# Attention block: every second score tile seeded by a matmul instead of a ScalarE copy

## The chip, the cores and the metric

The kernel runs on one NeuronCore of one Trainium2 chip. The metric is the time of one execution on the device in microseconds (us); lower is better. Each version is run several times and the median is given. A profile records one execution: the engines are PE (TensorE), DVE (VectorE), ACT (ScalarE), POOL (GpSimd) and SP (SyncE, which here only issues DMAs). PEld is the part of TensorE that loads weights, beside the matmuls.

## The reference

Input `x` is (4, 512, 48, 48) in float32: batch 4, 512 channels, 2304 positions. Everything is float32.

```python
mean, var = xg.mean(axis=(2, 3)), xg.var(axis=(2, 3))      # 32 groups of 16 channels
xn  = (xg - mean) * rsqrt(var + 1e-5) * gn_w + gn_b
qkv = einsum('oc,bct->bot', qkv_w, xn) + qkv_b             # 8 heads of 64 channels
weight = softmax(einsum('bct,bcs->bts', q * s, k * s))     # s*s = 1/8, 2304 x 2304 per head
a    = einsum('bts,bcs->bct', weight, v)
hout = einsum('oc,bct->bot', proj_w, a) + proj_b
return xn + hout
```

## The kernel before

**Tiling.** A batch is worked off as 4 pairs of heads (one head in partitions 0 to 63, one in 64 to 127). For each pair the 2304 queries form 6 blocks of `N` = 384, and the 2304 keys 18 tiles of 128. One *step* is one key tile against one query block of both heads, so a block has 18 steps, a pair 108 and a batch 432 (`BSTEPS`). Two steps form a *slot* (`GS` = 2): 9 slots to a block, 54 to a pair, 216 to a batch, 864 in all.

**A step.** The score tile of a step lies in PSUM, `scores[:, s % 2]`, 128 keys by 2 x 384 queries: even steps use slot 0 of it, odd steps slot 1. It is made of four terms. The first is the *seed*: minus the largest score of each query over a sample of products, the same value in all 128 partitions. ACT copies it from `seeds` into PSUM (`seed`, L784 to L795). On top of it PE accumulates three products (`make_scores`, L566 to L577), each as two matmuls of 64 rows, one for each head: k_hi x q_hi, k_lo x q_hi and k_hi x q_lo, where hi and lo are the two parts of a float32 number as float32r. The banks are opened once by `open_banks`, and the products are always issued with `start=False`, so that they add to what ACT wrote. Then ACT takes the exponential into `probs`, a ring of 8 steps (`exponentials`, L769), POOL adds it to the denominator `denom` (L1132, one add per step but for the first of a block), and PE multiplies it with the values into `oacc` (`make_pv`, L587).

**The row maxima.** 24 steps ahead (`AHEAD`), PE makes a *unit* per step: 128 queries against 256 or 512 keys (`UNIT_KEYS`, in turns), two matmuls into `aux_banks` (`max_unit`, L540). There is a single buffer for it: each unit waits until DVE has reduced the one before (`unit_max`, L893). When a block's 18 units are done, DVE negates and transposes the maxima, and SP sends them to DRAM and back into `seeds` (`send_max`, L372).

**The other work of PE.** Projections of q, k and v for what comes next are pieces of about 2.7 us each, cut into quarters: 18 of them per pair, in `pool_bank`. In the first three pairs of a batch (*inner* pairs) three of them are spread over each block's nine slots, with quarters 2, 2, 0, 1, 1, 2, 1, 1, 2 (`SPREAD`). In the last pair they stand whole in the slots named by `LAST_OWN_Q`, `LAST_NEXT_K`, `LAST_NEXT_Q` and `LAST_NEXT_V`; there DVE also takes the statistics of the next batch, and ACT normalizes its input, one item every second step from step `NORM_AT`. When a piece is full, ACT writes its high part or its values (`behind`, L797), and for q and k DVE writes the low part (`low_part`, L887), which frees `pool_bank`. The sum of the denominators of a block (`finish`, L557) also goes through `pool_bank`, after slot 2 of the next block, and DVE takes it up in four operations (`take_recip`, L972) in slots 3 and 4.

**Order.** All of it is one fixed order per engine. In each slot PE does: unit, scores of the even step, scores of the odd step, unit, quarters of a projection, the two value products of the slot before. ACT does: two exponentials, two seeds (of the next slot), then what lies behind a finished piece. DVE does: the reduction of each unit, and in the first half of the *next* slot, after its first reduction, the low part of a piece that was finished in this one (`low_parts`, L1028 to L1049). After a batch's last pair comes the output projection (`projection`, L657).

Of the kernel before, what the change touches and what calls it, by code (L numbers as in the profile page):

```python
# [5 lines left out]
def attention_block_program(nc, x, gn_w, gn_b, wqkv_t, bqk, bv, wproj_t, bproj, att, out):  # L6
# [38 lines left out]

    AHEAD = KT + 6

    UNIT_KEYS = (256, 512)
    EARLY_Q = 2
    PROBS_PRIMED = AHEAD + 1  # L50

# [12 lines left out]
    COEF_AT = (PAIRS - 1) * (T // 128) * (T // N) // GS + COEF_SLOT  # L64

# [105 lines left out]
    with ExitStack() as ctx:  # L171
# [32 lines left out]
        neg_max = sb("neg_max", [128, 32])  # L204
# [151 lines left out]
        def _(sp):  # L356
# [15 lines left out]
            def send_max(n, blk):  # L372


                par = blk % 2
                sp.wait_ge(neg_ready, n + 1)
                for i in range(4):
                    sp.dma_start(neg_rows[:, 32 * i:32 * (i + 1)],
                                 neg_cols[32 * i:32 * i + 2 * QT, :]).then_inc(neg_out, 16)
                sp.wait_ge(neg_out, 64 * (n + 1))  # L380
                if n >= 2:
                    sp.wait_ge(seeded, PRIMED + KT * (n - 1))
                sp.dma_start(seeds[par][:, :], neg_rows.rearrange("r q -> (r q)").partition_broadcast(128))\
                  .then_inc(seeds_in[par], 16)

            def put_block(b, blk):
# [119 lines left out]
        def _(pe):  # L506
# [58 lines left out]

            def make_scores(s, b):  # L566

                blk, kt = s // KT, s % KT
                par, queries = blk // CH % 2, chunk(blk % CH)
                keys = slice(kt * 128, (kt + 1) * 128)  # L570
                slot = scores[:, s % 2, :, 0:N]
                pe.wait_ge(seeded, PRIMED + BSTEPS * b + s + 1)
                for n, (ks, qs) in enumerate(((k_hi[par], q_hi), (k_lo[par], q_hi), (k_hi[par], q_lo))):
                    for e in range(2):
                        last = mm(slot[:, e, :], ks[head(e), keys], qs[head(e), queries],  # L575
                                  start=False, stop=(n == 2), skip_group_check=True)
                last.then_inc(scores_full, 1)  # L577

            def open_banks():

                for slot in range(2):
                    for e in range(2):
                        last = mm(scores[:, slot, e, 0:N], k_hi[0][head(e), 0:128], q_hi[head(e), chunk(0)],  # L583
                                  start=True, stop=True)
                last.then_inc(banks_opened, 1)

            def make_pv(s, b, last):  # L587
# [92 lines left out]
                                ins.then_inc(proj_full, 1)  # L680

            pe.sem_inc(pv_done, PRIMED)
            pe.wait_ge(consts_made, 4)
            units = 0
            for key in FIRST:
                kind, i, j = key
# [42 lines left out]
        def _(act):  # L729
# [54 lines left out]
            def seed(s, b, since=None):  # L784

                blk = s // KT
                if s % KT < 2:
                    act.wait_ge(seeds_in[blk % 2], 16 * (BLOCKS // 2 * b + blk // 2 + 1))
                if s < 2:
                    act.wait_ge(banks_opened, 1)  # L790
                    act.wait_ge(proj_saved, since)
                else:
                    act.wait_ge(probs_ready, PROBS_PRIMED + BSTEPS * b + s - 1)
                a(scores[:, s % 2, :, 0:N], seeds[blk % 2][:, :].rearrange("p (e n) -> p e n", n=N),  # L794
                  ACT.Copy).then_inc(seeded, 1)  # L795

            def behind(key, b, last):  # L797
# [11 lines left out]
            def stream(b, last):  # L809
                before, after = PLANS[last]  # L810
                for i in range(PAIRS * SLOTS):
                    for s in range(GS * i, GS * i + GS):
                        exponentials(s, b)
                    for s in range(GS * i + 2, min(GS * i + 4, BSTEPS)):
                        seed(s, b)
                    for key in completed(before[i]):
                        behind(key, b, last)
                    if i and i % BLOCK_SLOTS == 0:
                        save_o(b, i // BLOCK_SLOTS - 1)
                    for key in completed(after[i]):  # L820
                        behind(key, b, last)
                    for s in range(GS * i, GS * i + GS):
                        if s in NORM_STEPS and not last:
                            if NORM_STEPS[s] == 0:
                                wait_full(act, use(b, last, ("q", PAIRS - 1, CH - 1)))
                            normalize(NORM_STEPS[s], b + 1)
                    n = i - (PAIRS - 1) * SLOTS - SPLIT_AT
                    if 0 <= n < CT:
                        att_high(b, 0, slice(n, n + 1))
                save_o(b, BLOCKS - 1)  # L830

            def projection(b, last):

                att_high(b, 1)
                act.wait_ge(res_coefs_ready, b + 1)
                for n in range(PJ):
                    act.wait_ge(proj_full, PJ * b + n + 1)
                    if n >= 8:
                        act.wait_ge(out_ready, PRIMED + PJ * b + n - 7)
                    else:  # L840
                        act.wait_ge(added, PRIMED + ADDS * BLOCKS * (b + 1) - (RING - 1 - n // 2))
                    a(proj_sb[:, n % 8, :], scores[:, n // 2 % 2, n % 2, 0:N], ACT.Identity,  # L842
                      bias=res_b[:, n % CT:n % CT + 1]).then_inc(proj_saved, 1)
                    if n % CT == CT - 1 and n // CT + 2 < CH:
                        att_high(b, n // CT + 2)
                    if n == PJ - 3 and not last:
                        seed(0, b + 1, PRIMED + PJ * b + n + 1)
                    if n == PJ - 1 and not last:
                        seed(1, b + 1, PRIMED + PJ * b + n + 1)

            act.sem_inc(probs_ready, PROBS_PRIMED)
            for s in (o_saved, proj_saved, seeded):
# [19 lines left out]
                stream(b, last)  # L872
                projection(b, last)

            act.wait_ge(consts_made, 4)
            for s in range(2):
                seed(s, 0, PRIMED)
            for b in range(B):
                batch(b, b == B - 1)

# [2 lines left out]
        def _(dve):  # L883
# [16 lines left out]
            def negate_max(j, n, sent):  # L900

                dve.wait_ge(aux_done, n)
                v.tensor_reduce(neg_max[:, 0:2 * QT].rearrange("p (e t) -> p e t", t=QT),
                                maxima[:, :, QT * j:QT * (j + 1), :], AX.X, ALU.max, negate=True)\
                    .then_inc(negated, 1)
                if sent is None:
                    dve.wait_ge(negated, 1)
                else:
                    dve.wait_ge(negated, sent + 1)
                    dve.wait_ge(neg_out, 64 * sent)  # L910
                v.transpose(neg_cols[:, :], neg_max[:, :]).then_inc(neg_ready, 1)

            def take_stats(n, k):

# [110 lines left out]
                elif kind == "groupvar":  # L1025
                    group_variance(u)

            def low_parts(items):  # L1028
                return [key for key in completed(items) if key[0] in "qk"]

            def stream(b, last):
                before, _ = PLANS[last]
                for i in range(PAIRS * SLOTS + 1):
                    for s in range(GS * i, min(GS * i + GS, BSTEPS)):
                        unit_of_step(s, b, last)
                        if s % GS == 0 and i:
                            for key in low_parts(before[i - 1]):
                                behind(key, b, last)
                        for blk, piece in PIECES_AT.get(s, ()):
                            take_recip(b, blk, use(b, last, ("finish", blk // CH, blk % CH)), piece)  # L1040
                        if s in STATS_STEPS and not last:
# [8 lines left out]
                    if i == COEF_AT and not last:  # L1050
# [24 lines left out]
            v.memset(neg_max[:, :], 0.0).then_inc(consts_made, 1)  # L1075
# [114 lines left out]
```

## Time and profile before

| | |
|---|---|
| runs, median (lowest to highest) | 3874.93 us (3873.26 to 3875.47) |
| the profiled execution, its own time | 3873.26 us |
| its span, first to last instruction | 3871.6 us |
| PE, PEld busy | 3758.3 us (97%), 2297.4 us (59%) |
| ACT busy | 2879.6 us (74%) |
| POOL busy | 3001.5 us (78%) |
| DVE busy | 2220.4 us (57%) |

Busy time is the union of an engine's instructions. Consecutive matmuls overlap in the record (each lasts longer than the distance to the next), so PE's pace is read from the distance between starts in the timeline. The clock of TensorE was granted at 0.993 of full speed over the span.

### The profile page before, as it was taken

To read this page: it belongs to the slowest core of one execution; us is meant where nothing else is said; L and a number is where in the kernel's file an instruction comes from. 1 tells how busy PE (TensorE), PEld (TensorE's weight loads), DVE (VectorE), ACT (ScalarE), POOL (GpSimd) and SP (SyncE) were. 2 spreads that over 40 slices of the span, in tenths; PEclk is the share of its full clock that TensorE was granted. 3 is DMA by queue.
4 is the path that set the end of the run, shared out by engine and by line. 5 is a ranking of instruction groups with operands and counts; after the bars stand their busy time and mean duration, and the time that the engine had idled before them with its cause. 6 is when DMAs were issued, how large, how long until landed. Compare 5 with 4: busy or idle time off the path is not lost. (4 is left out here: it accounts for less than half of the span.)

```text
span 3871.6 us, 74532 instructions
## 1 busy us (share of the span) xinstructions
PE 3758.3 (97%) x30004; PEld 2297.4 (59%) x30004; DVE 2220.4 (57%) x2820; ACT 2879.6 (74%) x4037; POOL 3001.5 (78%) x1639
## 2 busy tenths in 40 slices
PE   6999999999999999999999999999999999999998
PEld 3565565646756565565675656556567565656546
DVE  4555556564555555566555565566555655555553
ACT  2777777787677777778757777777876777777785
POOL 0788888886488888887748888888774888888894
PEclk9999999999999999999999999999999999999999
DMA  2000000131400000012140000002214000000014
GB/s 78 14 23 25 16 23 25 37 85 49 139 20 18 23 22 21 20 57 78 37 142 19 22 22 16 25 19 79 72 31 132 22 19 23 20 20 19 20 36 135
DMA packets 133673, 165.02 MB, mean 43 GB/s; under 512 B 61648, under 2 KB 110800, under 8 KB 132816
## 3 DMA queue, kind: packets, MB, share of 16 engines
q1 hardware_dynamic: 133328, 160.26, 13.4%
q8 instruction: 237, 3.88, 0.4%
q14 instruction: 108, 0.88, 0.1%
HBM read 122.17 MB, written 38.04 MB: 41 GB/s over the span
## 5 line engine op out<-in xcount | busy, mean ns | idle before, releaser
L1132 POOL TENSOR_TENSOR denom<-denom,probs 128x768 f32<-128x768 f32 x1536 | 2825.3, 1839 | 502.4 <-ACT probs L781 310.7
L897 DVE TENSOR_REDUCE maxima<-aux_banks 128x2 f32<-128x512 f32 x1728 | 1656.2, 958 | 1444.6 <-PE aux_banks L545 1410.1
L781 ACT ACTIVATE probs<-scores 128x768 f32<-128x768 f32 x1728 | 1308.9, 809 | 694.1 <-PE scores L575 690.4
L794 ACT ACTIVATE scores<-seeds 128x768 f32<-128x768 f32 x1728 | 1339.7, 820 | 13.7 <-PE scores L583 10.2
L596 PE MATMUL oacc<-probs,vals 128*64 128x384 f32 x6912 | 1284.8, 491 | 0.0
L596 PEld LDWEIGHTS oacc<-probs,vals 128*64 128x64 f32 x6912 | 492.3, 137 | 502.8 <-issue 315.2
L545 PE MATMUL aux_banks<-k_hi,q_hi 64*128 64x512 f32 (+1 forms) x3456 | 696.0, 398 | 42.3 <-DVE maxima L897 35.1
L545 PEld LDWEIGHTS aux_banks<-k_hi,q_hi 64*128 64x128 f32 x3456 | 324.3, 184 | 636.6 <-issue 440.9
L575 PE MATMUL scores<-q_hi,k_hi 64*128 64x384 f32 x3456 | 604.2, 345 | 13.7 <-ACT scores L794 13.7
L575 PE MATMUL scores<-q_lo,k_hi 64*128 64x384 f32 x3456 | 589.0, 336 | 0.0
L575 PE MATMUL scores<-q_hi,k_lo 64*128 64x384 f32 x3456 | 588.7, 336 | 0.0
L1129 POOL TENSOR_TENSOR denom<-probs 128x768 f32<-128x768 f32 x96 | 175.5, 1828 | 317.1 <-ACT probs L781 317.1
L575 PEld LDWEIGHTS scores<-q_hi,k_hi 64*128 64x128 f32 x3456 | 327.4, 186 | 51.7 <-ACT scores L794 46.7
L575 PEld LDWEIGHTS scores<-q_lo,k_hi 64*128 64x128 f32 x3456 | 327.8, 185 | 0.0
L575 PEld LDWEIGHTS scores<-q_hi,k_lo 64*128 64x128 f32 x3456 | 327.8, 186 | 0.0
L523 PE MATMUL pool_bank<-xn,wq 128*64 128x384 f32 x1504 | 292.4, 503 | 7.3
L535 PE MATMUL pool_bank<-wv,xn 128*64 128x128 f32 x4416 | 287.9, 277 | 3.7
L523 PE MATMUL pool_bank<-xn,wk 128*64 128x384 f32 x1456 | 281.4, 499 | 8.1
L535 PEld LDWEIGHTS pool_bank<-wv,xn 128*64 128x64 f32 x4416 | 237.9, 137 | 57.8 <-issue 57.6
L523 PEld LDWEIGHTS pool_bank<-xn,wq 128*64 128x64 f32 x1504 | 95.4, 136 | 118.8 <-issue 101.9
L523 PEld LDWEIGHTS pool_bank<-xn,wk 128*64 128x64 f32 x1456 | 92.2, 136 | 115.1 <-issue 96.8
L842 ACT ACTIVATE probs<-scores,small 128x384 f32<-128x384 f32 x96 | 55.4, 580 | 126.3 <-PE scores L676 100.6
(91 smaller groups left out, 1554.1 us busy)
## 6 DMA issues: line engine op xcount, KB each, us to landing
seeds<-neg_rows SPq DMA_DIRECT2D x96, 384.0 KB, 3.5
xtile<-x SPq DMA_DIRECT2D x72, 384.0 KB, 3.1
att<-o_norm SPq DMA_DIRECT2D x96, 192.0 KB, 1.9
probs<-x SPq DMA_DIRECT2D x24, 768.0 KB, 4.9
out<-probs SPq DMA_DIRECT2D x24, 768.0 KB, 6.8
xtile<-att SPq DMA_DIRECT2D x12, 768.0 KB, 4.6
att_raw<-att SPq DMA_DIRECT2D x12, 768.0 KB, 7.0
neg_rows<-neg_cols SPq DMA_DIRECT2D x384, 0.8 KB
```

The source lines that it names most:

```text
L523: last = mm(to[head(e), 0:N], w[:, k, head(e)], xn[:, k, chunk(c)], start=(k == 0), stop=(k == CT - 1))
L535: last = mm(to[head(half), i * 128:(i + 1) * 128], xn[:, k, t0:t0 + D], wv[:, k, :], start=(k == 0), stop=(k == CT - 1))
L545: last = mm(aux_banks[:, e, 0:UNIT_KEYS[kc % 2]], q_hi[head(e), qt * 128:(qt + 1) * 128], k_hi[p % 2][head(e), unit_keys(kc)], start=True, ...
L575: last = mm(slot[:, e, :], ks[head(e), keys], qs[head(e), queries], start=False, stop=(n == 2), skip_group_check=True)
L596: ins = mm(oacc[head(e), 0:N], vals[p % 2][:, kt, head(e)], prob(s)[:, e * N:(e + 1) * N], start=(kt == 0), stop=(kt == KT - 1))
L781: a(prob(s).rearrange("p (h n) -> p h n", n=N), scores[:, s % 2, :, 0:N], ACT.Exp, scale=SCALE).then_inc(probs_ready, 1)
L794: a(scores[:, s % 2, :, 0:N], seeds[blk % 2][:, :].rearrange("p (e n) -> p e n", n=N), ACT.Copy).then_inc(seeded, 1)
L842: a(proj_sb[:, n % 8, :], scores[:, n // 2 % 2, n % 2, 0:N], ACT.Identity, bias=res_b[:, n % CT:n % CT + 1]).then_inc(proj_saved, 1)
L897: v.tensor_reduce(maxima[:, :, qt, kc], aux_banks[:, :, 0:UNIT_KEYS[kc % 2]], AX.X, ALU.max)\
L1129: gp.tensor_tensor(acc, prob(s - 1), prob(s), ALU.add).then_inc(added, 1)
L1132: gp.tensor_tensor(acc, acc, prob(s), ALU.add).then_inc(added, 1)
```

## The change

1. **Seeds.** ACT copies the seed for even steps only. For odd steps PE makes it: two more matmuls with 64 rows (one for each head), stationary operand `shares`, filled with 1/64, moving operand the 384 columns of `seeds` of that head, with `start=True`. The sum over 64 equal rows times 1/64 gives the seed. `seeds` and `neg_max` become float32r. `make_scores` for an odd step waits for the exponential of the step two before (which ACT's seed did), and in the second step of a block for `seeds`. `open_banks` opens two banks instead of four, and ACT's second seed at the start of a batch goes away.
2. **Units.** `UNIT_KEYS` from (256, 512) to (320, 448): the same 768 keys in a slot.
3. **Low parts.** DVE writes the low part in the slot in which the piece is finished, after its second reduction, not in the next slot after the first one.
4. **Last pair.** Five of the six k pieces and one q piece stand 1 to 3 slots earlier, the group variance one slot earlier (14), the coefficients three slots earlier (15), and the normalization begins at step 33 instead of 39.

```diff
-    UNIT_KEYS = (256, 512)
+    UNIT_KEYS = (320, 448)
-    LAST_NEXT_K = (24, 25, 27, 28, 31, 32)
-    LAST_NEXT_Q = (33, 34)
+    LAST_NEXT_K = (21, 22, 25, 26, 28, 30)
+    LAST_NEXT_Q = (32, 34)
-    MEAN_SLOT, VAR_SLOT, COEF_SLOT = 13, 15, 18
-    NORM_AT, NORM_EVERY = 39, 2
+    MEAN_SLOT, VAR_SLOT, COEF_SLOT = 13, 14, 15
+    NORM_AT, NORM_EVERY = 33, 2
...
-        seeds = [sb(f"seeds{i}", [128, 2 * N]) for i in range(2)]
+        seeds = [sb(f"seeds{i}", [128, 2 * N], fp32r) for i in range(2)]
+        shares = sb("shares", [128, 128], fp32r)
...
                 if n >= 2:
-                    sp.wait_ge(seeded, PRIMED + KT * (n - 1))
+                    sp.wait_ge(seeded, PRIMED + KT // 2 * (n - 1))
+                    sp.wait_ge(probs_ready, PROBS_PRIMED + KT * (n - 1))
...
-                pe.wait_ge(seeded, PRIMED + BSTEPS * b + s + 1)
+                if s % 2 == 0:
+                    pe.wait_ge(seeded, PRIMED + BSTEPS // 2 * b + s // 2 + 1)
+                else:
+                    if s >= 2:
+                        pe.wait_ge(probs_ready, PROBS_PRIMED + BSTEPS * b + s - 1)
+                    if kt == 1:
+                        pe.wait_ge(seeds_in[blk % 2], 16 * (BLOCKS // 2 * b + blk // 2 + 1))
+                    for e in range(2):
+                        mm(slot[:, e, :], shares[head(e), :], seeds[blk % 2][head(e), e * N:(e + 1) * N],
+                           start=True, stop=False)
...
-                    for s in range(GS * i + 2, min(GS * i + 4, BSTEPS)):
-                        seed(s, b)
+                    if GS * i + 2 < BSTEPS:
+                        seed(GS * i + 2, b)
...
-                    if n == PJ - 1 and not last:
-                        seed(1, b + 1, PRIMED + PJ * b + n + 1)
...
             def stream(b, last):
                 before, _ = PLANS[last]
-                for i in range(PAIRS * SLOTS + 1):
-                    for s in range(GS * i, min(GS * i + GS, BSTEPS)):
+                for i in range(PAIRS * SLOTS):
+                    for s in range(GS * i, GS * i + GS):
                         unit_of_step(s, b, last)
-                        if s % GS == 0 and i:
-                            for key in low_parts(before[i - 1]):
-                                behind(key, b, last)
...
-                    if i == PAIRS * SLOTS:
-                        for key in low_parts(before[i - 1]):
-                            behind(key, b, last)
-                    else:
-                        for key in completed(before[i]):
-                            if key[0] not in "qk":
-                                behind(key, b, last)
+                    for key in completed(before[i]):
+                        behind(key, b, last)
...
+            v.memset(shares[:, :].bitcast(fp32), 1.0 / D).then_inc(consts_made, 1)
```

## Rows read from the trace of the kernel before

**Rows 1.** The page: busy time by engine, and granted TensorE clock in 40 slices
```profile
PE 3758.3 (97%) x30004; PEld 2297.4 (59%) x30004; DVE 2220.4 (57%) x2820; ACT 2879.6 (74%) x4037; POOL 3001.5 (78%) x1639
...
PEclk9999999999999999999999999999999999999999
```

**Rows 2.** Windows: a typical inner pair, and the sum over all 12 inner pairs
```profile
539.20:758.60 219.40, 217.93 (x1803) 129.99 (x1803) 127.82 (x156) 170.62 (x240) 187.15 (x103) 1.00 0.07 21
...
sum 2632.50, PE 2612.67 PEld 1556.71 DVE 1529.06 ACT 2048.89 POOL 2238.47; mean PE 217.72 PEld 129.73 DVE 127.42 ACT 170.74 POOL 186.54
```

**Rows 3.** Groups of instructions, shapes apart: busy us, mean ns, idle before and releaser
```profile
L794 ACT ACTIVATE scores<-seeds 128x768 f32<-128x768 f32 x1728 | 1339.7, 820 | 13.7 <-PE scores L583 10.2 <-DMA seeds<-neg_rows 2.9
...
L897 DVE TENSOR_REDUCE maxima<-aux_banks 128x2 f32<-128x1024 f32 x864 | 1059.3, 1226 | 372.0 <-PE aux_banks L545 338.9
L575 PE MATMUL scores<-q_hi,k_hi 64*128 64x384 f32 x3456 | 604.2, 345 | 13.7 <-ACT scores L794 13.7
L897 DVE TENSOR_REDUCE maxima<-aux_banks 128x2 f32<-128x512 f32 x864 | 596.9, 691 | 1072.6 <-PE aux_banks L545 1071.2
```

**Rows 4.** Timeline of PE, first slot of a block in an inner pair (start us, us)
```profile
575.66 0.34 PE L575 MATMUL scores<-q_hi,k_hi 64*128 64x384 f32 x2
...
576.19 0.34 PE L575 MATMUL scores<-q_hi,k_hi 64*128 64x384 f32 x2
...
576.71 0.40 PE L545 MATMUL aux_banks<-k_hi,q_hi 64*128 64x512 f32 x2
577.23 1.51 PE L523 MATMUL pool_bank<-xn,wq 128*64 128x384 f32 x8
```

**Rows 5.** Timeline of all engines, slots 2 to 6 of the block before
```profile
548.70 1.51 ACT L781 ACTIVATE probs<-scores 128x768 f32<-128x768 f32 x2 [0.90 <-PE scores L575]
...
552.62 0.40 PE L545 MATMUL aux_banks<-k_hi,q_hi 64*128 64x512 f32 x2
...
553.11 0.87 PE L523 MATMUL pool_bank<-xn,wq 128*64 128x384 f32 x4
...
556.47 0.40 PE L545 MATMUL aux_banks<-k_hi,q_hi 64*128 64x512 f32 x2
556.80 0.87 PE L523 MATMUL pool_bank<-xn,wq 128*64 128x384 f32 x4
...
558.06 1.66 DVE L995 TENSOR_TENSOR o_norm<-o_raw,recip 128x384 f32<-128x384 f32 x1
...
559.11 0.34 PE L575 MATMUL scores<-q_hi,k_hi 64*128 64x384 f32 x2
559.63 0.68 DVE L897 TENSOR_REDUCE maxima<-aux_banks 128x2 f32<-128x512 f32 x1
...
560.37 0.49 PE L545 MATMUL aux_banks<-k_hi,q_hi 64*128 64x512 f32 x2
...
564.56 0.61 DVE L890 SCALAR_TENSOR_TENSOR q_lo<-pool_bank,bias_q,q_hi 128x384 fp32r<-128x384 f32 x1
...
564.82 0.40 PE L545 MATMUL aux_banks<-k_hi,q_hi 64*128 64x512 f32 x2
564.83 0.35 SPq L383 DMA_DIRECT2D seeds<-neg_rows  x1
...
565.32 0.87 PE L523 MATMUL pool_bank<-xn,wq 128*64 128x384 f32 x4
```

**Rows 6.** Timeline, slots without projection work, last pair of the last batch
```profile
3651.66 0.34 PE L575 MATMUL scores<-q_hi,k_hi 64*128 64x384 f32 x2
...
3652.26 0.44 PE L575 MATMUL scores<-q_hi,k_hi 64*128 64x384 f32 x2
...
3654.89 0.34 PE L575 MATMUL scores<-q_hi,k_hi 64*128 64x384 f32 x2
```

**Rows 7.** Windows: last pair of the last batch; third block of a last pair
```profile
3608.80:3823.40 214.60, 197.99 (x1397) 107.97 (x1395) 107.01 (x127) 170.04 (x235) 190.26 (x103) 0.98 0.09 27
...
1785.00:1826.40 41.40, 37.84 (x256) 20.29 (x254) 25.42 (x34) 33.69 (x46) 30.26 (x17) 0.92 0.27 82
```

More of the change, by code:

```diff
@@ L57, in attention_block_program @@
     LAST_OWN_Q = (0, 1, 3, 4)
-    LAST_NEXT_K = (24, 25, 27, 28, 31, 32)
-    LAST_NEXT_Q = (33, 34)
+    LAST_NEXT_K = (21, 22, 25, 26, 28, 30)
+    LAST_NEXT_Q = (32, 34)
     LAST_NEXT_V = (35, 36, 37, 39, 40, 41)
     STATS_AT, STATS_EVERY = 1, 2
-    MEAN_SLOT, VAR_SLOT, COEF_SLOT = 13, 15, 18
-    NORM_AT, NORM_EVERY = 39, 2
-    COEF_AT = (PAIRS - 1) * (T // 128) * (T // N) // GS + COEF_SLOT
+    MEAN_SLOT, VAR_SLOT, COEF_SLOT = 13, 14, 15
+    NORM_AT, NORM_EVERY = 33, 2
     SPLIT_AT = 43
@@ L203, in attention_block_program @@
         maxima = sb("maxima", [128, 2, KT, CH])
-        neg_max = sb("neg_max", [128, 32])
+        neg_max = sb("neg_max", [128, 32], fp32r)
         neg_cols = sb("neg_cols", [128, 32])
@@ L381, in send_max @@
                 if n >= 2:
-                    sp.wait_ge(seeded, PRIMED + KT * (n - 1))
-                sp.dma_start(seeds[par][:, :], neg_rows.rearrange("r q -> (r q)").partition_broadcast(128))\
+                    sp.wait_ge(seeded, PRIMED + KT // 2 * (n - 1))
+                    sp.wait_ge(probs_ready, PROBS_PRIMED + KT * (n - 1))
+                sp.dma_start(seeds[par][:, :].bitcast(fp32), neg_rows.rearrange("r q -> (r q)").partition_broadcast(128))\
                   .then_inc(seeds_in[par], 16)
@@ L575, in make_scores @@
                         last = mm(slot[:, e, :], ks[head(e), keys], qs[head(e), queries],
-                                  start=False, stop=(n == 2), skip_group_check=True)
+                                  start=False, stop=(n == 2), skip_group_check=(s % 2 == 0))
                 last.then_inc(scores_full, 1)
             def open_banks():
[L581 to L584, printed above, removed]
+                for e in range(2):
+                    last = mm(scores[:, 0, e, 0:N], k_hi[0][head(e), 0:128], q_hi[head(e), chunk(0)],
+                              start=True, stop=True)
                 last.then_inc(banks_opened, 1)
@@ L682, in _ @@
             pe.sem_inc(pv_done, PRIMED)
-            pe.wait_ge(consts_made, 4)
+            pe.wait_ge(consts_made, 5)
             units = 0
@@ L793, in seed @@
                     act.wait_ge(probs_ready, PROBS_PRIMED + BSTEPS * b + s - 1)
-                a(scores[:, s % 2, :, 0:N], seeds[blk % 2][:, :].rearrange("p (e n) -> p e n", n=N),
+                a(scores[:, 0, :, 0:N], seeds[blk % 2][:, :].bitcast(fp32).rearrange("p (e n) -> p e n", n=N),
                   ACT.Copy).then_inc(seeded, 1)
@@ L873, in batch @@
                 projection(b, last)
-            act.wait_ge(consts_made, 4)
-            for s in range(2):
-                seed(s, 0, PRIMED)
+            act.wait_ge(consts_made, 5)
+            seed(0, 0, PRIMED)
             for b in range(B):
@@ L910, in negate_max @@
                     dve.wait_ge(neg_out, 64 * sent)
-                v.transpose(neg_cols[:, :], neg_max[:, :]).then_inc(neg_ready, 1)
+                v.transpose(neg_cols[:, :], neg_max[:, :].bitcast(fp32)).then_inc(neg_ready, 1)
             def take_stats(n, k):
@@ L1042, in stream @@
                             take_stats(STATS_STEPS[s], b + 1)
-                    if i == PAIRS * SLOTS:
-                        for key in low_parts(before[i - 1]):
-                            behind(key, b, last)
-                    else:
-                        for key in completed(before[i]):
-                            if key[0] not in "qk":
-                                behind(key, b, last)
-                    if i == COEF_AT and not last:
+                    for key in completed(before[i]):
+                        behind(key, b, last)
+                    if i == (PAIRS - 1) * SLOTS + COEF_SLOT and not last:
                         coefs(b + 1)
@@ L1074, in _ @@
             v.memset(ones[:, :], 1.0).then_inc(consts_made, 1)
-            v.memset(neg_max[:, :], 0.0).then_inc(consts_made, 1)
+            v.memset(neg_max[:, :].bitcast(fp32), 0.0).then_inc(consts_made, 1)
+            v.memset(shares[:, :].bitcast(fp32), 1.0 / D).then_inc(consts_made, 1)
             for n in range(XITEMS):
```

2 lines of the change are left out of this document (removed).

## The prediction

> **What bounds the kernel now.** I read the page first, for the one engine that is full. PE is busy 97% of the span, POOL 78%, ACT 74%, DVE 57%, and the clock row is full speed in every slice [rows 1]. A busy PE need not be one at its peak, so the next view is the windows by stage. The 12 inner pairs are 2632.5 of the 3871.6 us, and PE is busy in 2612.7 of them; POOL has 2238.5, ACT 2048.9 [rows 2]. Then the timeline, for PE's pace. Six pairs of score matmuls lie between 575.66 and 576.71, 0.175 us a pair, with no hole, at full clock [rows 4]. A matmul of 384 columns at 2.4 GHz is 0.160 us, so the two heads of a pair run side by side, and little but streaming is left in the 0.175. What is left to win in an inner pair are short waits of PE that the busy share hides, because the records of matmuls overlap. From the unit to the projection behind it takes 0.33 us where nothing is waited for (556.47 to 556.80), but 0.52 in slot 0 of a block (576.71 to 577.23), 0.49 in slot 3 (552.62 to 553.11) and 0.50 in slot 6 (564.82 to 565.32). In slot 5 the second unit starts 1.26 us behind the scores (559.11 to 560.37) where 1.05 is the plain distance, and its matmul is 0.09 longer than usual [rows 4, 5]. So PE is the bound, and nearly all of its time is work. ACT has slack: its exponential of an inner slot follows 0.90 us of idle [rows 5].
>
> **Seeds: what is added on PE.** 864 odd steps get one more pair of 64-row matmuls of 384 columns. The trace has no such matmul with `shares`, but it has the same form 10,368 times (L575, in three groups like the one of [rows 3]), in the same place between other scores. From above I bound its price by the measured spacing with the exposed start of a matmul that waited (0.44 instead of 0.34, [rows 6]), 0.275 us, and from below by 384 columns at 2.4 GHz, 0.160. I take 0.175 [rows 4], as nothing in the steady stream makes it wait. In all that is 864 x 0.175 = 151 us of PE work, 113 of it in the 648 inner slots.
>
> The Trainium skill (TensorE: Matmul & The Clock Gate, section "Back-to-back issue gap") gives a warm distance of N/2.4 + 2.5 ns for a matmul by itself. By that the pair would be an estimated 162.5 ns and the addition 140 us instead of 151. The row is taken.
>
> **Seeds: what is removed on ACT.** 864 of 1728 copies at 0.820 us [rows 3], 708 us of issued work. In an inner slot this buys nothing by itself, for ACT is idle there already. Where there is no projection piece it does buy something: the second scores start 0.60 us behind the first (3651.66 to 3652.26) where three pairs are 0.525, and the first matmul is 0.10 longer, because ACT's second seed is late [rows 6]. Such a slot is 3.23 us (3651.66 to 3654.89). The wait of about 0.17 goes, the seed pair of 0.175 comes: no change in these slots.
>
> **New waits of the seed matmul.** It needs the exponential of the step two before. That is the second of two which end at 550.21 (548.70 + 1.51), and the odd step that would want it starts three pairs (0.525) ahead of the unit at 552.62, at 552.10 [rows 5]: covered by 1.9 us. If the cover were gone, PE would stand with value products and units behind it, and DVE and POOL behind these. In the second step of a block it needs `seeds`, issued at 564.83 for the block that starts at 575.66 [rows 4, 5]: 10.8 us ahead. SP's added wait is on exponentials a block old. All three cost nothing.
>
> **Units 320 and 448.** PE streams 768 columns a slot as before: nothing. DVE's reductions go by length, 1226 - 691 ns for 512 more elements [rows 3], so they become 0.82 and 1.09 us instead of 0.69 and 1.23. The first gets 0.13 longer, but the second unit also comes 0.175 later, so the shorter slack does not bind. Nothing.
>
> **Low parts at once.** DVE's low part stands at 564.56 behind the first reduction of slot 6, and PE's next piece waits for the bank that it frees [rows 5]. Written one half slot earlier it is done before. That removes 0.17 us in slot 6 and 0.19 in slot 0, but only where the piece before was q or k, 4 blocks of 6 in a pair (the v pieces are freed by ACT): 4 x 0.36 = 1.4 us a pair. DVE would block in front of the next unit if ACT's high part were late; ACT now comes to it a copy (0.820) earlier, so I see no price. The wait in slot 3 is for `take_recip`'s transpose of the denominators, which isn't moved: kept at 0.16. In slot 5 the wait is 0.21 plus 0.09, behind `o_norm` (558.06, 1.66 us) and the reduction at 559.63 [rows 5]. The second unit is now wanted 0.175 x 2 = 0.35 later counted from slot 4, and the longer reduction takes 0.13 of that back. That leaves a wait of some hundredths, so I take 0.25 of the 0.30 as gone: 1.5 us a pair.
>
> **Inner pairs, sum.** +54 x 0.175 = +9.45, -1.4, -1.5: +6.5 us a pair, +78 over 12. Bounds at this price of a pair: nothing recovered +113; all the waits named recovered, slot 3 too, 9.45 - 1.4 - 1.8 - 1.0 = +5.2 a pair, +63.
>
> **Last pairs.** Three of them have 18 slots with pieces (+18 x 0.175 = 3.2) and 36 without (0, above). Block 3 of such a pair takes 41.4 us with PE busy 37.8 and ACT 33.7 [rows 7]: idle time in which normalization and coefficients stand in the way. A lighter ACT and an earlier normalization should give back some; I take +3 each, +9, between -3 (all 3.6 idle of that block, and more, gone) and +9.45 each (nothing recovered). The moved k and q pieces are the same PE work. The last batch's last pair has 214.6 us with PE busy 198.0 and POOL 190.3 [rows 7], with four pieces only: +1, between 0 and +9. At three starts of a batch a seed behind the last projection output goes (about -0.3 each), and two pairs of opening matmuls (-0.35): -1.
>
> **Sum.** 78 + 9 + 1 - 1 = +87 on the profiled 3873.3 (span 3871.6 plus 1.7 around it): 3960; the median of the runs shown is 1.7 above that execution, so 3962. Low end: 63 - 9 + 0 - 1 = +53, less 864 x 0.015 = 13 if the pair is 0.160: +40, 3915. High end: 113 + 28 + 9 = +150, 4025; the wholly dearer pair is a rival.
>
> **Rivals.**
> - *PE has room after all, and the relief of ACT counts (faster).* For it: ACT and POOL are the next busiest, and PEld is busy only 59% [rows 1]. If the seed pairs ran in time that PE has anyhow, the inner pairs would lose 2.9 us each (-35), the slots without pieces 0.17 each (about 150 slots, -25), and the last pairs up to 9: near -65, 3810. It decides when a pair costs less than the 2.9/54 = 0.054 us per slot that is recovered. Against it: the spacing of 0.175 between pairs with nothing to wait for [rows 4]. Chance 4%. The Trainium skill (Perfetto Trace Analysis, section "Identifying the Most-Contended Engine") would point this way: matmul busy time is no good measure, weight-load busy share and the occupancy of the others are, and the fullest is to be relieved first; here that is POOL and ACT. In this case the start distances speak for PE.
> - *No change.* The seed costs about what is recovered, by half-hidden pairs: 3875. Chance 3%.
> - *The two seed matmuls do not run side by side, or wait for a drain.* Then a pair costs twice 0.175, 0.35 us: +151 on top, 4113. For it: the stationary operand is a new one, and float32r with `start=True` is seen here only with its own groups. Against it: form, rows and banks are those of L575. Chance 5%.
> - *The new wait on the exponential binds in slots with normalization or table loads*, where ACT is late by several us: these stalls exist before as waits for ACT's seed, and can only get shorter. It is inside the range.
>
> **Chances.** The forecast has 88%. All outside it is under 2 in 10, so I narrow the range to where it is likeliest, 3925 to 4010. What this kernel's measurement can tell from no change is 0.2%, 8 us. Faster 0.04, same 0.03, slower 0.93.
>
> **What would show it.** In the profile after: ACT busy down by about 700 us; PE busy up by nearly the whole loss, plus what it no longer waits; the seed pair 0.175 us in front of the odd step's scores; an inner pair at 225.9 instead of 219.4 us; the distance from unit to projection 0.33 in slots 0 and 6 and still about 0.5 in slot 3; the second unit of slot 5 about 1.25 behind the scores (1.05 + 0.175 and a rest). The prediction is wrong if an inner pair isn't longer than 224, if the pair is spaced by something other than 0.16 to 0.19, or if the last pairs shrink.

## The result, and the profile after

The kernel after takes 3937.8 us (median of 4 runs, 3936.87 to 3939.83) against 3874.1 for the one before on the same chip: ratio 1.0168, 95% interval 1.0155 to 1.0179. It is 64 us slower; +87 was forecast, in a range of 3925 to 4010 that holds the time.

The page of the kernel after, busy time by engine (against [rows 1]):
```profile
span 3936.0 us, 77117 instructions
...
PE 3842.4 (98%) x31730; PEld 2451.3 (62%) x31730; DVE 2223.0 (56%) x2821; ACT 2275.7 (58%) x3173; POOL 3002.6 (76%) x1639
```
ACT lost 604 us of busy time, PE's grew by 84, and the span grew by 64.4. The windows of the kernel after say where. First one inner pair, and the sum over the 12 (against [rows 2]):
```profile
3448.40:3673.30 224.90, 224.53 (x1910) 139.49 (x1910) 127.54 (x156) 132.99 (x186) 187.14 (x103) 1.00 0.06 19
sum 2695.50, PE 2689.66 PEld 1671.34 DVE 1525.96 ACT 1594.31 POOL 2240.90; mean PE 224.14 PEld 139.28 DVE 127.16 ACT 132.86 POOL 186.74
```
Then the sum of the three last pairs with their projections that have another batch behind them:
```profile
sum 877.90, PE 849.55 PEld 577.35 DVE 527.44 ACT 509.70 POOL 570.33; mean PE 283.18 PEld 192.45 DVE 175.81 ACT 169.90 POOL 190.11
```
And the last pair of the last batch with its projection:
```profile
sum 262.70, PE 242.38 PEld 162.93 DVE 125.98 ACT 148.53 POOL 190.28; mean PE 242.38 PEld 162.93 DVE 125.98 ACT 148.53 POOL 190.28
```
The same two stretches in the windows of the kernel before, first the three last pairs:
```profile
sum 877.20, PE 844.68 PEld 551.66 DVE 517.65 ACT 621.98 POOL 571.66; mean PE 281.56 PEld 183.89 DVE 172.55 ACT 207.33 POOL 190.55
```
and the end of the last batch:
```profile
sum 262.80, PE 240.85 PEld 150.52 DVE 130.27 ACT 185.81 POOL 190.26; mean PE 240.85 PEld 150.52 DVE 130.27 ACT 185.81 POOL 190.26
```
So the inner pairs give +63.0 (2695.5 - 2632.5), the last pairs +0.7, the end -0.1, and what comes ahead of the first pair +0.8: 64.4. All of the loss lies where PE is full.

The new wait of the seed matmuls, on the exponential of the step two before, bound nowhere: neither they nor their weight loads have any idle time in front of them.
```profile
L582 PE MATMUL scores<-seeds,shares 64*128 64x384 f32 x1728 | 292.5, 334 | 0.0
L582 PEld LDWEIGHTS scores<-seeds,shares 64*128 64x128 f32 x1728 | 163.5, 185 | 0.0
```

Timeline of PE in the kernel after, a slot 0 (against [rows 4]); L582 is the seed pair:
```profile
591.99 0.33 PE L586 MATMUL scores<-q_lo,k_hi 64*128 64x384 f32 x2
592.16 0.33 PE L582 MATMUL scores<-seeds,shares 64*128 64x384 f32 x2
592.33 0.34 PE L586 MATMUL scores<-q_hi,k_hi 64*128 64x384 f32 x2
...
592.86 0.37 PE L546 MATMUL aux_banks<-k_hi,q_hi 64*128 64x448 f32 x2
593.15 1.51 PE L524 MATMUL pool_bank<-xn,wq 128*64 128x384 f32 x8
```
The seed pair stands 0.17 behind the scores ahead of it and 0.17 before those behind. The projection follows the unit after 0.29, where before it was 0.52 in this slot; without a wait it is 0.33 behind a unit of 512 keys [rows 5] and 0.29 behind one of 448. Slot 3 has kept a wait, 0.42 from unit to projection:
```profile
563.77 0.37 PE L546 MATMUL aux_banks<-k_hi,q_hi 64*128 64x448 f32 x2
564.19 0.87 PE L524 MATMUL pool_bank<-xn,wq 128*64 128x384 f32 x4
```

### The profile page after: what moved, and what is told of

It is laid out like the page before. It is cut to its first block, busy times and chain, and to the rows that moved or that the text cites. A ratio compares the mean times of both kernels' runs of the same rounds, so it can differ in the third digit from the quotient of the medians.

```text
span 3936.0 us, 77117 instructions
## 1 busy us (share of the span) xinstructions
PE 3842.4 (98%) x31730; PEld 2451.3 (62%) x31730; DVE 2223.0 (56%) x2821; ACT 2275.7 (58%) x3173; POOL 3002.6 (76%) x1639
## 4 chain that ended last, share of the span: by engine, by line
PE 66%; POOL 4%; DVE 2%; DMA 1%; issue 1%; ACT 0%; POOLq 0%; SPq 0%; DVEq 0%; ACTq 0%
PE oacc L606 20%; PE scores L586 16%; PE pool_bank L524 10%; PE aux_banks L546 8%; PE pool_bank L536 5%; POOL denom L1129 3%; PE scores L582 3%; PE scores L686 2%; PE pool_bank L563 1%; DMA out<-probs 1%; DVE maxima L904 1%; DMA probs<-x 0%; ACT probs L791 0%; DVE probs L1065 0%; DVE att_lo L1008 0%
## 5 line engine op out<-in xcount | busy, mean ns | idle before, releaser
L904 DVE TENSOR_REDUCE maxima<-aux_banks 128x2 f32<-128x640 f32 x1728 | 1657.9, 959 | 1318.3 <-PE aux_banks L546 1288.9
L606 PEld LDWEIGHTS oacc<-probs,vals 128*64 128x64 f32 x6912 | 478.6, 137 | 512.0 <-issue 394.7
L546 PE MATMUL aux_banks<-k_hi,q_hi 64*128 64x448 f32 (+1 forms) x3456 | 683.4, 391 | 41.2 <-DVE maxima L904 35.0
L804 ACT ACTIVATE scores<-seeds 128x768 f32<-128x768 f32 x864 | 703.0, 814 | 12.0 <-PE scores L593 9.8
L586 PE MATMUL scores<-q_hi,k_hi 64*128 64x384 f32 x3456 | 586.7, 335 | 7.6 <-ACT scores L804 7.4
L582 PE MATMUL scores<-seeds,shares 64*128 64x384 f32 x1728 | 292.5, 334 | 0.0
L582 PEld LDWEIGHTS scores<-seeds,shares 64*128 64x128 f32 x1728 | 163.5, 185 | 0.0
```

Of the source, the lines that this page charges most:

```text
L546: last = mm(aux_banks[:, e, 0:UNIT_KEYS[kc % 2]], q_hi[head(e), qt * 128:(qt + 1) * 128], k_hi[p % 2][head(e), unit_keys(kc)], start=True, ...
L582: mm(slot[:, e, :], shares[head(e), :], seeds[blk % 2][head(e), e * N:(e + 1) * N], start=True, stop=False)
L606: ins = mm(oacc[head(e), 0:N], vals[p % 2][:, kt, head(e)], prob(s)[:, e * N:(e + 1) * N], start=(kt == 0), stop=(kt == KT - 1))
L804: a(scores[:, 0, :, 0:N], seeds[blk % 2][:, :].bitcast(fp32).rearrange("p (e n) -> p e n", n=N), ACT.Copy).then_inc(seeded, 1)
L904: v.tensor_reduce(maxima[:, :, qt, kc], aux_banks[:, :, 0:UNIT_KEYS[kc % 2]], AX.X, ALU.max)\
```

## The experiments

Every ratio is to the kernel before, with its 95% interval. "Order" and "lateness" are the two theories on why the waits of slots 0 and 6 are gone: because DVE's low part comes earlier (this was the prediction's), or because PE itself arrives later by its seed pair. The length of a slot is the distance from its first scores to those of the next slot, in the PE timeline; a slot is called plain when PE waits for nothing in it. In the kernel before a plain slot takes 3.69 us with one quarter of a projection in it and 4.34 with two. Means of slots are over the 12 inner pairs.

**The parts taken singly and together.** The seeds on ACT, all else as after:
```diff
# the kernel before, plus
+    UNIT_KEYS = (320, 448)
+    LAST_NEXT_K, LAST_NEXT_Q, VAR_SLOT, COEF_SLOT, NORM_AT as after
+    low parts at once (the DVE stream of the kernel after)
```
Expected: 

> The kernel before with parts 2 to 4 of the change (units 320/448, low parts at once, last pair moved) and all seeds still on ACT. Theory of the prediction (order): the waits of 0.36 us in 4 of 6 blocks of an inner pair go because the low part comes earlier, so -17 us in the inner pairs, and a few us from the last pairs: about 3850. Rival (lateness): in the kernel after, these waits went because PE itself arrives 0.17 us later per slot, so without the seed pairs nothing is recovered, and a low part that waits for ACT even holds up DVE's next reduction: 3870 to 3885.

Measured 3946.3 us, 1.019 (1.0175 to 1.0205). Neither theory had this: the three parts without the seed matmuls cost as much as the whole change. The windows of an inner pair give 225.3 us (219.4 before) with PE busy 224.3:
```profile
sum 225.30, PE 224.27 PEld 130.22 DVE 126.54 ACT 170.61 POOL 187.31; mean PE 224.27 PEld 130.22 DVE 126.54 ACT 170.61 POOL 187.31
```
The timeline of the same run, first slot of that pair, shows what PE's second unit waits for:
```profile
549.74 0.33 PE L575 MATMUL scores<-q_hi,k_hi 64*128 64x384 f32 x2
549.95 0.83 DVE L897 TENSOR_REDUCE maxima<-aux_banks 128x2 f32<-128x640 f32 x1 [2.00 <-PE aux_banks L545]
...
550.83 0.19 PEld L545 LDWEIGHTS aux_banks<-k_hi,q_hi 64*128 64x128 f32 x2 [0.19 <-DVE maxima L897]
550.83 0.47 PE L545 MATMUL aux_banks<-k_hi,q_hi 64*128 64x448 f32 x2
551.24 1.51 PE L523 MATMUL pool_bank<-xn,wq 128*64 128x384 f32 x8
```
The first reduction, now 0.83 long, ends at 550.78. Without a wait the second unit would start 1.05 behind the scores, at 550.79; it starts at 550.83. That is 0.04 late, but the wait is its weight load's (0.19 of idle, until DVE has reduced the maxima), and a load that nothing holds up runs ahead of its matmul, here by 0.10 in the kernel before:
```profile
556.37 0.19 PEld L545 LDWEIGHTS aux_banks<-k_hi,q_hi 64*128 64x128 f32 x2
```
With the load late the matmul is 0.47 long instead of 0.37, and the projection follows after 0.41 instead of 0.29. From the scores to the projection it is 1.50 now, against 1.34 (1.05 + 0.29) for the same units without the wait and 1.38 (1.05 + 0.33) in the kernel before [rows 5]. So a matmul that is 0.04 late costs PE 0.16; the slot of two quarters grew by a little less, from 4.34 to 4.47, and the slot of one quarter from 3.69 to 3.82.

This run also shows the price of part 3 with a full ACT. In the first four blocks of a pair slot 6 takes 3.97, 0.14 more than the slots without another wait. DVE's low part now stands in front of the first reduction and waits 1.14 for ACT's high part, which comes behind two seeds:
```profile
574.76 0.62 DVE L890 SCALAR_TENSOR_TENSOR q_lo<-pool_bank,bias_q,q_hi 128x384 fp32r<-128x384 f32 x1 [1.14 <-ACT q_hi L735]
...
575.30 0.81 DVE L897 TENSOR_REDUCE maxima<-aux_banks 128x2 f32<-128x640 f32 x1
```

**Part 2 alone**, in the kernel before:
```diff
-    UNIT_KEYS = (256, 512)
+    UNIT_KEYS = (320, 448)
```
Expected: 

> The kernel before with part 2 alone (units of 320 and 448 keys, all seeds on ACT). If the 0.13 us per slot that the run with ACT's seeds showed is the longer first reduction, for which PE's second unit waits when no seed pair comes between, this kernel has it too: about +0.13 in each of the slots, 3960 to 3985, in slots 0 and 6 more, since the late low part adds to it. If it came from the low parts being at once: about 3872.

Measured 3950.0 us, 1.0193 (1.0179 to 1.0207), 10 us below the low end of what was expected: the slots that had a wait already did not all grow (slot 5 even went from 4.64 to 4.49). The balanced units by themselves are the +75. They cost next to nothing in the kernel after only because the seed pair stands in front of the second unit.

**Part 1 alone**, the seeds by matmul:
```diff
# the kernel after, with UNIT_KEYS, the last pair's plan and the DVE stream of before
-    UNIT_KEYS = (320, 448)
+    UNIT_KEYS = (256, 512)
...
+                        if s % GS == 0 and i:
+                            for key in low_parts(before[i - 1]):
+                                behind(key, b, last)
...
```
Expected: 

> The kernel before with part 1 alone (odd seeds by matmul). Order: slots 0 and 6 keep their waits, so the kernel is 17 us slower than the one after in the inner pairs, and the last pairs lose what their new plan gave: about 3960. Lateness: PE's own delay of 0.17 us covers those waits of 0.17 to 0.19, so the inner pairs are as in the kernel after (224.9 us each) and only the last pairs differ: 3938 to 3950.

Measured 3935.3 us, 1.0162 (1.0147 to 1.0177). Lateness holds: an inner pair is 224.8 us, and slots 6 and 0 have no wait to speak of with the low parts still late. The timeline of PE in slots 6 and 0 of this run, 0.35 from unit to projection (0.33 without a wait):
```profile
574.61 0.42 PE L546 MATMUL aux_banks<-k_hi,q_hi 64*128 64x512 f32 x2
574.96 0.87 PE L524 MATMUL pool_bank<-xn,wq 128*64 128x384 f32 x4
...
586.87 0.42 PE L546 MATMUL aux_banks<-k_hi,q_hi 64*128 64x512 f32 x2
587.22 1.51 PE L524 MATMUL pool_bank<-xn,wq 128*64 128x384 f32 x8
```
The wait of slot 3, which the kernel after still has, is gone too, 0.33 from unit to projection:
```profile
562.39 0.40 PE L546 MATMUL aux_banks<-k_hi,q_hi 64*128 64x512 f32 x2
562.72 0.87 PE L524 MATMUL pool_bank<-xn,wq 128*64 128x384 f32 x4
```
In this run the slots of one quarter take 3.86 to 3.88, slot 3 included, where the kernel after has 3.86 and, in slot 3, 4.00. So the seed pair alone covers that wait as well, and the longer first reduction of part 2 brings it back. The seeds alone are the whole loss; the other three parts together give nothing that the intervals can tell.

**The units back in the kernel after:**
```diff
-    UNIT_KEYS = (320, 448)
+    UNIT_KEYS = (256, 512)
```
Expected: 

> The kernel after with the units back at 256 and 512 keys. Lateness: the seed pair alone covers every wait, also the one of 0.15 in slot 3, and what remains is 0.17 a slot: 3930 to 3938, as with the seeds alone. If the balanced units save PE something that counts: 3945 or more.

Measured 3935.8 us, 1.0155 (1.0142 to 1.0169): as the seeds alone, and slot 3 is at 3.86 here too. The 12 inner pairs are 3.7 us shorter than in the kernel after; over the whole kernel the difference of 2 us is inside the intervals.

**The low parts late in the kernel after**, its units of 320 and 448 kept:
```diff
+                        if s % GS == 0 and i:
+                            for key in low_parts(before[i - 1]):
+                                behind(key, b, last)
...
```
Expected: 

> The kernel after with the low parts of q and k back in the next slot, behind its first reduction. Order: +1.4 us per inner pair, +17 in all, 3955, and unit to projection in slots 0 and 6 at about 0.47 instead of 0.29. Lateness: the wait is nearly covered by the 0.17 that PE comes later, but the first reduction is 0.13 longer, so a rest of 0.1 to 0.15 in 48 x 2 slots: 3943 to 3950.

Measured 3958.8 us, 1.0221 (1.0204 to 1.0238): +21, nearly all of it in the inner pairs (2717.2 against 2695.5). Slot 6 goes from 3.85 to 4.04 and slot 0 from 4.50 to 4.68, where the piece before is q or k. Slot 6 has 0.48 from unit to projection:
```profile
579.82 0.37 PE L546 MATMUL aux_banks<-k_hi,q_hi 64*128 64x448 f32 x2
580.30 0.87 PE L524 MATMUL pool_bank<-xn,wq 128*64 128x384 f32 x4
```
With the longer first reduction, order counts after all: the seed pair's lateness is spent on the 0.13 of the reduction, and part 3 has to make up for what part 2 takes.

**The plan of the last pair undone** in the kernel after:
```diff
-    LAST_NEXT_K = (21, 22, 25, 26, 28, 30)
-    LAST_NEXT_Q = (32, 34)
+    LAST_NEXT_K = (24, 25, 27, 28, 31, 32)
+    LAST_NEXT_Q = (33, 34)
-    MEAN_SLOT, VAR_SLOT, COEF_SLOT = 13, 14, 15
-    NORM_AT, NORM_EVERY = 33, 2
+    MEAN_SLOT, VAR_SLOT, COEF_SLOT = 13, 15, 18
+    NORM_AT, NORM_EVERY = 39, 2
```
Expected: 

> The kernel after with the last pair's plan of before (part 4 undone). The three last pairs with their projections were +9 us on my account and +1 in the profile. If the new plan is what gave the rest back, they get 2 to 3 us longer each: 3944 to 3947. If the seed pair falls into waits that were there anyhow, the plan is worth nothing: 3938.

Measured 3940.2 us, 1.0175 (1.0158 to 1.0192). Against the kernel after that is +2, inside the intervals. In the profiles the three last pairs with their projections take 881.0 (293.4, 294.1, 293.5) against 877.9, so the plan may be worth about 1 each. With the old plan the seed pairs, 28 us of them in these stretches, cost some +4 against the kernel before (877.2). Most fall into waits that were there, as in the slots without pieces; the rest isn't shown one by one.

**The price of a pair by itself:**
```diff
-                    for e in range(2):
-                        mm(slot[:, e, :], shares[head(e), :], seeds[...], start=True, stop=False)
+                    for half in range(2):
+                        for e in range(2):
+                            mm(slot[:, e, :], shares[head(e), :], seeds[...], start=(half == 0), stop=False)
...
-            v.memset(shares[:, :].bitcast(fp32), 1.0 / D)
+            v.memset(shares[:, :].bitcast(fp32), 0.5 / D)
```
Expected: 

> The kernel after with every odd seed made in two pairs of matmuls, each with 1/128 as its weights, so that the sum is the same seed: the price of a pair by itself, with ACT's work as in the kernel after. If PE is the bound and a pair costs its distance of 0.171 us in all but the last batch's last pair (54 slots, which POOL holds up): 810 x 0.171 = +138 over the kernel after, 4076, less up to 11 that the waits left in slot 3 cover. If the net loss of the change (64 us in 864 pairs, 0.074 each) were the price of a pair: 4002.

Measured 4077.6 us, 1.0529 (1.0513 to 1.0544), 140 above the kernel after: 0.173 for each of 810 pairs on the mean. In the inner pairs PE is now busy in all of the span:
```profile
sum 2803.30, PE 2803.30 PEld 1773.77 DVE 1510.99 ACT 1662.40 POOL 2239.87; mean PE 233.61 PEld 147.81 DVE 125.92 ACT 138.53 POOL 186.66
```
Against 2695.5 that is +107.8 for 648 pairs, or 0.166 each; the three last pairs with their projections get +31.4 for 162 pairs, the end +2.0 for 54. The mean hides that they don't all cost the same. A slot without a wait grew by 0.18 to 0.20 (3.85 to 4.03 or 4.05, 4.50 to 4.69), and slot 3 by only 0.03 (4.00 to 4.03), because there the pair takes the place of the wait. The expectation hit 4076 with a pair too cheap and a cover of slot 3 that it only allowed for, and the two cancel. The timeline of PE has both pairs in one row, and 0.36 to the next scores instead of 0.17, 0.19 for the added pair:
```profile
572.80 0.52 PE L583 MATMUL scores<-seeds,shares 64*128 64x384 f32 x4
573.16 0.34 PE L587 MATMUL scores<-q_hi,k_hi 64*128 64x384 f32 x2
```

**The waits removed by order, seeds all on ACT.** First `o_norm` alone, one step later:
```diff
-            return [t + i for i in range(PIECES)]
+            return [t, t + 1, t + 2, t + 4]
```
Expected: 

> The kernel before with the multiplication that makes o_norm one step later, and nothing else. Its own share of the waits is 0.3 us in slot 5 of 72 blocks and some of the last pairs: -21 us, 3851. Rival: the wait goes to the second reduction and the first unit of slot 6: 3872.

Measured 3854.4 us, 0.9944 (0.993 to 0.9957): -21 against 3875.1 on that chip, as the spacings said. Then with the low parts at once, and ACT's high part ahead of its odd seed:
```diff
+                    if GS * i + 2 < BSTEPS:
+                        seed(GS * i + 2, b)
+                    for key in done:
+                        if key[0] in "qk":
+                            behind(key, b, last)
+                    if GS * i + 3 < BSTEPS:
+                        seed(GS * i + 3, b)
...
```
Expected: 

> The kernel before (all seeds on ACT, units 256/512), with the same waits removed by order alone: ACT writes the high part of q and k ahead of the odd seed, DVE the low part at once, and the multiplication that makes o_norm stands one step later, behind the first reduction of slot 5. If the waits are worth what their spacings say, 0.36 x 4 + 0.3 x 6 = 3.2 us per inner pair: -38 us, 3834. Rival: a wait is moved, not removed (the odd seed now comes late, or the second reduction of slot 5 behind o_norm): 3872.

Measured 3831.5 us, 0.989 (0.9876 to 0.9903), 44 us faster than before and so some 107 faster than the kernel after. An inner pair:
```profile
533.80:750.10 216.30, 215.84 (x1804) 128.61 (x1804) 128.74 (x156) 170.41 (x240) 187.29 (x102) 1.00 0.08 21
```
3.1 us less than in [rows 2] with ACT's load unchanged. The waits were there to be had without giving PE the seeds.

**Steps further.** That kernel with the last pair's plan of the kernel after (the diff of the plan above, turned round). Expected: 

> The kernel with the waits removed by order (high part first, low part at once, o_norm a step later; measured at 3831.5) and part 4 of the change (the last pair's new plan). If the plan spreads the pieces over slots in which PE waits for ACT, -2 us in each of three last pairs: 3826. Rival: with two seeds per slot on ACT the earlier normalization only moves ACT's queue: 3832.

Measured 3830.4 us, 0.9891 (0.9877 to 0.9906): no difference that can be told. With the sum of the denominators earlier, for the wait of slot 3:
```diff
-                    whole(after, s0 + BLOCK_SLOTS * (j + 1) + FIN_AFTER, ("finish", p, j))
+                    whole(before, s0 + BLOCK_SLOTS * (j + 1) + FIN_AFTER, ("finish", p, j))
...
-            return [t, t + 1, t + 2, t + 4]
+            return [t - 1, t, t + 2, t + 4]
```
Expected: 

> The kernel with the waits removed by order, and the sum of the denominators issued ahead of the value products of slot 2 instead of behind them, with DVE's transpose of it in the second half of slot 2 and the reciprocal and second transpose a step apart. The last wait named, 0.16 us in slot 3 of 72 blocks, should go: -11 us, 3820. Rival: POOL's denominator is not ready that early, so that PE waits for it instead: 3831 to 3850.

Measured 3828.8 us, 0.9887 (0.9873 to 0.9902), no more than 3 of the 11. Slot 3 is at its plain 3.69 us (3.84 before), but slot 6, where the piece before is q or k, grew from 3.75 to 3.88. The timeline of slots 5 and 6:
```profile
553.46 1.91 DVE L1002 TENSOR_TENSOR o_norm<-o_raw,recip 128x384 f32<-128x384 f32 x1
...
556.90 0.57 DVE L897 SCALAR_TENSOR_TENSOR q_lo<-pool_bank,bias_q,q_hi 128x384 fp32r<-128x384 f32 x1
...
557.40 0.68 DVE L904 TENSOR_REDUCE maxima<-aux_banks 128x2 f32<-128x512 f32 x1
557.51 0.34 PE L575 MATMUL scores<-q_hi,k_hi 64*128 64x384 f32 x2
...
558.13 0.50 PE L545 MATMUL aux_banks<-k_hi,q_hi 64*128 64x512 f32 x2
```
`o_norm` is 1.91 long, and everything of DVE behind it is late, down to the first reduction, which ends at 558.08; the second unit, due at 558.04 (557.51 + 0.53), waits for it. I took it for the low part's doing, and put that ahead of the negation (with part 4 too):
```diff
                     for key in completed(before[i]):
                         behind(key, b, last)
+                    while ended:
+                        negate_max(*ended.pop())
```
Expected: 

> The kernel with the early sum of the denominators (3828.8), with the new plan of the last pair, and in slot 5 DVE's low part ahead of the negation and transpose of the maxima (0.4 us in front of it before). There the wait of slot 3 had gone but 0.13 had come in slot 6 (3.90 instead of 3.77 us), because o_norm lasted 1.91 instead of 1.76 and pushed the low part. If the low part is what holds slot 6, the 0.20 above the plain 3.70 goes in 48 slots: -9 us, and with -1 for the plan 3819. Rival: the late maxima delay the next seeds, or the wait in slot 6 has another cause: 3828.

Measured 3832.1 us, 0.9898 (0.9881 to 0.9914), and slot 6 at 3.96. This expectation was wrong. The wait is for the first reduction, which has all of DVE's queue in front of it in whatever order; changing places in that queue moves nothing away.

## Why the prediction was right, and where it was off

**The bound.** PE bound the inner pairs, and taking 604 us off ACT bought nothing there. Shown by the double pair (+107.8 in the inner pairs, with PE busy in all of their 2803.3 us) and by the waits removed with ACT's load unchanged (-44).

**The price of the pair.** 0.175 was taken from the spacing of the scores. It is 0.17 in the timeline of the kernel after; with the seeds alone the plain slots grew by 0.17 to 0.18 (3.69 to 3.87, 4.34 to 4.51 or 4.52). A second pair costs 0.18 to 0.20 where nothing swallows a part of it. The prediction's estimate of 162.5 ns, worked out from the Trainium skill (TensorE: Matmul & The Clock Gate, section "Back-to-back issue gap") for a matmul by itself, would make the double pair 132 in 810 pairs, not 140. The measured distances decide, and the row was the better price.

**Inner pairs.** Forecast +6.5 each, +78; measured +63.0. This is the mis-sized term. An ordinary inner pair went from 219.4 to 224.9, +5.5: a slot without a wait grew by 0.155 to 0.16 (3.69 to 3.85, 4.34 to 4.50) instead of 0.175, since the pair is 0.17 and the units of 320 and 448 give back 0.01 to 0.02; that is 1.0 less over 54 slots. The rest is that the four first pairs of a batch grew by only 4.7 on the mean. Slots 0, 5 and 6 stand at their plain time or within 0.02 of it, as forecast. ACT's busy time, forecast to fall by about 700, fell by 604: 864 x 0.820 counts each copy in full, while copies overlap in the record with each other and with what stands beside them.

**Why it was recovered** was wrong in part. The prediction put the 1.4 us of slots 0 and 6 down to the low part at once. The seeds alone, with late low parts, have those slots free of waits: PE's own lateness covers them. The size came out because the low part was needed in the kernel after, but to undo what the units of 320 brought.

**Slot 3.** The prediction kept this wait at 0.16, since `take_recip` isn't moved, and the kernel after has it (3.84 to 4.00). But the seeds alone, and the kernel after with units of 256 and 512, have slot 3 at 3.86 without it. The seed pair's lateness would have covered it too; the 0.13 of the longer first reduction brought it back. The number was right by luck: two effects that the step left out cancel.

**Units: nothing.** Right as argued for the change as a whole, for the second unit comes later by the seed pair. But the step did not say what they cost without that cover: 75 us, more than the whole change. Nor did it see that they take from the late low part and from slot 3 the cover that the seed pair gives them.

**Last pairs.** Forecast +9, less about 1 at the starts of batches; measured +0.7 for both. The slots without pieces were rightly priced at nothing: 3.23 before, 3.21 to 3.23 after. The further absorption (28 us of seed pairs costing 4 with the old plan, the plan itself 3 in the profiles) was put too low. How much of it is the second seed at a batch's start and how much the waits around statistics and coefficients wasn't tried apart. A part may be the clock. The prediction took it as full speed throughout, from a row of 40 slices, but the windows of these three stretches show a granted clock of 0.98, 0.98 and 0.99 before, and 0.99 in all three after. The first of them went from 293.1 to 291.9, while the other two grew by 0.6 and 1.3: one of three shrank, and the shrinking of last pairs was named in the prediction as a sign of being wrong. What the clock is worth there isn't shown. The last batch's last pair: forecast +1, measured 0 with its projection.

**The rivals.** The relief of ACT as a gain (its terms in the prediction add up to -69, not -65) is refuted in the inner pairs by the double pair and by the faster kernels, which leave ACT its full load. PEld was 59% busy, POOL and ACT 78% and 74% [rows 1], and yet PE was the one to relieve; the distance between starts decided. The Trainium skill (Perfetto Trace Analysis, section "Identifying the Most-Contended Engine"), by which the fullest engine is relieved first and TensorE isn't judged by matmul busy time, pointed the other way. No drain and no serial run of the two heads was seen: 0.17 a pair. The rival of a binding wait on the exponential did not come true either: no idle time before L582.

## What to carry to other kernels

Before moving work onto an engine that is full, price it by the distance between starts in its timeline, and price separately the short waits that the delay will swallow; then ask whether those waits can be had without it. Here they were worth 44 us by order alone, where the move cost 64. Test the parts of a change singly: two of these cost 63 and 75 us alone, and with the rest of the change 64 together, because one hid the other.

## What the runs showed of the hardware

A second unit that was 0.04 us late cost PE 0.16 (1.50 instead of 1.34 from scores to projection), since the weight load carries the wait, and a load that isn't ahead of time delays what follows: the matmul is 0.47 instead of 0.37 long, the projection 0.41 instead of 0.29 behind it.

DVE's multiplication of two SBUF tensors (`o_norm`, 128x384) took 1.66 us in the kernel before, and, issued one step later, 1.76 and 1.91 us in two of the others. In the timeline of the kernel before, with POOL's add that is under way at its start:
```profile
557.47 1.82 POOL L1132 TENSOR_TENSOR denom<-denom,probs 128x768 f32<-128x768 f32 x1
558.06 1.66 DVE L995 TENSOR_TENSOR o_norm<-o_raw,recip 128x384 f32<-128x384 f32 x1
```
The same two in the kernel with the waits removed:
```profile
554.03 1.83 POOL L1128 TENSOR_TENSOR denom<-denom,probs 128x768 f32<-128x768 f32 x1
554.52 1.76 DVE L1002 TENSOR_TENSOR o_norm<-o_raw,recip 128x384 f32<-128x384 f32 x1
```
And POOL's add beside the `o_norm` of 553.46 above, with the early sum:
```profile
553.12 1.83 POOL L1128 TENSOR_TENSOR denom<-denom,probs 128x768 f32<-128x768 f32 x1
```
In the three it ends 0.43, 0.42 and 0.42 after that add has ended, whenever it was issued. The rest of the trace bears it out. Of the 96 in the kernel before, 91 began while POOL was at work and ended 0.41 to 0.44 after that POOL instruction did; the other five began with POOL idle and took 0.55 to 0.56. So nearly all of its work comes after the add, and its length is the rest of POOL's. The Trainium skill (SBUF — State Buffer, section "Who interferes with whom") has VectorE and GpSimd share one pair of ports under an exclusive lock; the rows agree.

Issuing such an operation earlier gains nothing while the same add is under way. With the early sum PE and DVE come out of slot 3 earlier, and POOL's add does not come earlier by as much: it starts 0.47 behind the scores of slot 5 (552.65 to 553.12) instead of 0.33 (553.70 to 554.03). `o_norm`, 0.8 behind these scores in both, then lasts 0.15 longer. Slot 6 so took back about 6 us (0.13 in 48 slots) of the some 10 that slot 3 gave (0.14 in 72).
